# Statistics of the second token group ahead of a weight split, and the softplus's small operations on GpSimd

## The chip, the cores and the metric

The kernel runs on all 8 cores of one Trainium2 chip. Each core takes one of 8 batch entries and computes the whole block for it; the cores don't talk to each other. The metric is the device time of the slowest core in microseconds (us).

## The reference

For each batch entry, x has 1024 tokens of 256 channels. D = 256, H = 384.

```
xn  = layernorm(x)                                  # per token, eps 1e-5
gate = xn Wg^T ; u = xn Wi^T                        # 384 channels
y   = causal depthwise conv of u, 4 taps, + conv_b
ig  = sigmoid(y lru_Wi^T + lru_bi)
rg  = sigmoid(y lru_Wg^T + lru_bg)
alpha = exp(-8 * softplus(lam) * rg)                # lam: one number per channel
beta  = sqrt(1 - alpha^2 + 1e-6)
h_t = alpha_t h_(t-1) + beta_t ig_t y_t             # scan over tokens
hawk = (gelu(gate) * h) Wo^T

xp  = xn of the token before (zero ahead of the first token)
xr  = mu_r xn + (1-mu_r) xp ; xk = mu_k xn + (1-mu_k) xp
ffn = sigmoid(xr W_r) * (relu(xk W_k)^2 W_v)
out = x + hawk + ffn
```

What matters here: xr and xk need the difference of neighbouring tokens, and softplus(lam) is needed once, as 384 numbers, before the first alpha.

## The kernel before

The 1024 tokens of a core are two groups, A and B, of 512. Each engine has its own program, written out by hand as a fixed list of calls (TensorE from line 519, ScalarE from 635, VectorE from 819, GpSimd from 954, the load queue SP from 276); an engine runs its list in order, and waits on semaphores stand where data comes from another engine. There is no planner: the place of a call in the list is its place in time.

Channels lie on the 128 partitions after a transpose, so H = 384 is three channel blocks (c = 0, 1, 2) and D = 256 two. Most products are made from two halves of each operand: a high half, rounded by ScalarE (`round_weight`, line 545, for weights), and a low half, the difference, computed by VectorE (`split_weight`, line 735, for weights; `split_xt`, line 740, and `low`, line 788, for data). A product is three passes, hi x hi, lo x hi and hi x lo (line 317).

What happens around the change, in the order of VectorE's list:

- `statistics`, `variance` and `normalise` (lines 712 to 733) take the layernorm of token tiles. For group A in two halves, with ScalarE's square root between. For group B all four tiles at once (lines 856 to 860): VectorE writes std (variance plus eps, line 859), GpSimd raises it to the power -0.5 (line 965), and VectorE normalises; SP is released by the last normalised tile to load the x of the residual over group B's input.
- `split_weight("Wi")`, `split_xt` and `difference` (lines 829 to 838) feed TensorE's u product and the token mixes. Between them, line 834 takes -|lam| as min(-lam, lam) and lines 835 and 836 halve the two gate biases.
- `mix_k` and `mix_r` (lines 763 to 770) make xk and xr of group A; TensorE's k and r products wait for them.
- `tap` (line 772) is one tap of the convolution for one channel block. The taps of block c wait for ScalarE's `take_u` (line 573), which copies u and starts y.
- `softplus_begin` (line 811), between the taps, takes e = exp(-|lam|) from ScalarE (line 647), and computes q = e / (2 + e) and q^2 in four small operations on 128x3 numbers. `after` (line 706) makes each of them wait for the one ahead.
- `split_weight("Wg")`, the three `high`, `split_weight("lru_Wi")`, the three `low`, and `split_weight("lru_Wg")` at line 855 end the list ahead of group B's statistics.

GpSimd makes constants at the start, then runs `softplus_end` (line 941): a chain of 18 small operations, each waiting for the one before: log1p(e) as a polynomial in q^2, plus max(lam, 0), times -4, which is half_c, the scale and bias of the exponential that gives alpha. Then comes rstd of group B (line 965).

TensorE's list is: some matmuls to keep its clock up, transposes of A, u of A in two halves, k, r and gate of A, input gate of A (line 464), transposes of B (line 347), recurrence gate of A (line 472, the first reader of lru_Wg's low half), u of B, v of A, and then group B's products and the two outputs.

Of the kernel before, what the change touches and what calls it, by code (L numbers as in the profile page):

```python
# [5 lines left out]
ALU = mybir.AluOpType  # L6
# [5 lines left out]
P = 128  # L12
# [46 lines left out]
def hawk_rwkv_block(nc: bass.Bass, x: bass.AP, x_t: bass.AP, weights: bass.AP, params: bass.AP, out_t: bass.AP, D, H):  # L59
# [8 lines left out]
    KD, KH = D // P, H // P  # L68
# [11 lines left out]
    with ExitStack() as ctx:  # L80
        def sb(name, shape, dt=F32):
            return ctx.enter_context(nc.sbuf_tensor(name, shape, dt))

        def sem(name):
            return ctx.enter_context(nc.semaphore(name))
# [24 lines left out]
        half_bi = sb("half_bi", [P, KH])  # L110
        half_bg = sb("half_bg", [P, KH])
        half_c = sb("half_c", [P, KH])
        sp = sb("sp", [P, 8, KH])
        beta_bias = sb("beta_bias", [P, 1])
        eps_bias = sb("eps_bias", [P, 1])
        minus_half = sb("minus_half", [P, TT])
        table_probe = sb("table_probe", [P, 1 + 9])


# [47 lines left out]
        def whole(tile, name):  # L167
            _, k, n = WCOL[name]
            return tile[:, SCOL[name]:SCOL[name] + k * n]
# [5 lines left out]
        def pcol(name, k=0, n=1):  # L175
            at = PCOL[name][0]
            return par[:, at + k:at + k + n]
# [17 lines left out]
        w_hi_ready = {n: sem(f"w_hi_ready_{n}") for n in SPLIT}  # L195
        w_lo_ready = {n: sem(f"w_lo_ready_{n}") for n in SPLIT}
        p_loaded = sem("p_loaded")
        setup_dve = sem("setup_dve")
        bias_ready = sem("bias_ready")
        quotient_ready = sem("quotient_ready")  # L200
        decay_ready = sem("decay_ready")
        setup_act = sem("setup_act")
        setup_pool = sem("setup_pool")
# [340 lines left out]
        def _(act):  # L544
# [86 lines left out]
            def preload_table(function, n):  # L631

                nc.scalar.activation(table_probe[:, 1 + n:2 + n], table_probe[:, 0:1], function)  # L633
# [9 lines left out]
            take_xt(1)  # L643
            round_weight("Wg")
            preload_table(ACT.Exp, 1)
            act.wait_ge(setup_dve, 1)
            nc.scalar.activation(sp[:, 1, :], sp[:, 0, :], ACT.Exp).then_inc(setup_act, 1)
            act.wait_ge(p_loaded, 16)
            for c in range(KH):
# [51 lines left out]
        @block.vector  # L701
        def _(dve):
            V = nc.vector
            done = [0]

            def after(ins):

                done[0] += 1
                ins.then_inc(setup_dve, 1)
                dve.wait_ge(setup_dve, done[0])  # L710

            def statistics(chunk, g, tiles):
                for j in tiles:
                    dve.wait_ge(x_loaded[g][j // HALF], 16)
                    e = V.bn_stats(stats[:, j, :], x_in[g][:, j, :])  # L715
                e.then_inc(stats_ready, 1)
# [7 lines left out]
            def normalise(chunk, g, tiles):  # L724
                t = slice(tiles.start, tiles.stop)
                if g == A:
                    dve.wait_ge(std_ready, chunk + 1)
                    V.reciprocal(rstd[:, t], std[:, t]).then_inc(rstd_ready, 1)
                dve.wait_ge(rstd_ready, chunk + 1)
                for j in tiles:  # L730
                    e = V.tensor_scalar(xn[:, j, :], x_in[g][:, j, :], mean_var[:, j, 0:1], rstd[:, j:j + 1],
                                        ALU.subtract, ALU.mult)
                    e.then_inc(xn_ready, 1)

            def split_weight(name):
                dve.wait_ge(w_hi_ready[name], 1)
                V.tensor_tensor(whole(w_lo, name), raw[name], whole(w_hi, name).bitcast(F32), ALU.subtract
                                ).then_inc(w_lo_ready[name], 1)
# [7 lines left out]
            def difference(taken, now, n):  # L746

                dve.wait_ge(xt_taken, taken)
                if now >= T:
                    dve.wait_ge(r_ready, 1)  # L750
                at = now % T
                V.tensor_tensor(xr[:, :, at:at + n], xt[:, :, 1 + now:1 + now + n], xt[:, :, now:now + n],  # L752
                                ALU.subtract).then_inc(diff_ready, 1)

            def mix(g, dst, mu, ready):

                before = slice(g * T, (g + 1) * T)
                for k in range(KD):
                    e = V.scalar_tensor_tensor(out=dst[:, k, :], in0=xr[:, k, :], scalar=pcol(mu, k),  # L759
                                               in1=xt[:, k, before], op0=ALU.mult, op1=ALU.add)  # L760
                e.then_inc(ready, 1)

            def mix_k(g):
                dve.wait_ge(diff_ready, g + 2)
                if g:
                    dve.wait_ge(k_ready, g)
                mix(g, xk, "mu_k", xk_ready)

            def mix_r(g):
                mix(g, xr, "mu_r", xr_ready)  # L770
# [37 lines left out]
                V.scalar_tensor_tensor(out=acc[g][:, c, t], in0=v_psum[g][:, c, t], scalar=0.5,  # L808
                                       in1=x_res[g][:, c, t], op0=ALU.mult, op1=ALU.add).then_inc(ready, 1)

            def softplus_begin():

                dve.wait_ge(setup_act, 1)
                after(V.tensor_scalar(sp[:, 2, :], sp[:, 1, :], 2.0, None, ALU.add))
                after(V.reciprocal(sp[:, 3, :], sp[:, 2, :]))
                after(V.tensor_tensor(sp[:, 4, :], sp[:, 1, :], sp[:, 3, :], ALU.mult))
                V.tensor_tensor(sp[:, 5, :], sp[:, 4, :], sp[:, 4, :], ALU.mult).then_inc(quotient_ready, 1)

            lam = pcol("lam", 0, KH)
            V.memset(xt[:, :, 0:1], 0.0).then_inc(halo_ready, 1)  # L820
            V.memset(u[:, :, 0:HALO], 0.0).then_inc(halo_ready, 1)
            first, second, every = range(0, HALF), range(HALF, TT), range(TT)
# [7 lines left out]
            split_xt(0, half_tokens[0])  # L830
            dve.wait_ge(halo_ready, 2)
            difference(1, 0, HT)
            dve.wait_ge(p_loaded, 16)
            after(V.scalar_tensor_tensor(out=sp[:, 0, :], in0=lam, scalar=-1.0, in1=lam, op0=ALU.mult, op1=ALU.min))
            V.tensor_scalar(half_bi[:, :], pcol("bi", 0, KH), 0.5, None, ALU.mult).then_inc(bias_ready, 1)
            V.tensor_scalar(half_bg[:, :], pcol("bg", 0, KH), 0.5, None, ALU.mult).then_inc(bias_ready, 1)
            split_xt(1, half_tokens[1])
            difference(XT_A, HT, HT)
            mix_k(A)
            mix_r(A)  # L840
            tap(A, 2, 0)
            softplus_begin()
            tap(A, 2, 1)
            for n in (1, 0):
                tap(A, n, 0)
# [6 lines left out]
            split_weight("lru_Wi")  # L852
            for c in range(KH):
                low(A, c)
            split_weight("lru_Wg")
            statistics(2, B, every)
            variance(2, every)
            dve.wait_ge(var_ready, 3)
            V.tensor_scalar(std[:, :], mean_var[:, :, 1], EPS, None, ALU.add).then_inc(std_ready, 1)
            normalise(2, B, every)  # L860
            input_gated_A()
            split_xt(2, slice(0, T))
# [42 lines left out]
            for c in range(KH):  # L905
# [3 lines left out]
                                       op0=ALU.add, op1=ALU.mult).then_inc(xbB_ready[c], 1)  # L909
# [20 lines left out]
        @block.gpsimd  # L930
        def _(pool):
            G = nc.gpsimd
            steps = [4]

            def after(ins):

                steps[0] += 1
                ins.then_inc(setup_pool, 1)
                pool.wait_ge(setup_pool, steps[0])

            def softplus_end():

                pool.wait_ge(quotient_ready, 1)
                after(G.tensor_scalar(sp[:, 6, :], sp[:, 5, :], 1.0 / (2 * LOG1P_TERMS + 1), None, ALU.mult))
                for n in range(LOG1P_TERMS - 1, 0, -1):
                    after(G.tensor_scalar(sp[:, 6, :], sp[:, 6, :], 1.0 / (2 * n + 1), None, ALU.add))  # L946
                    after(G.tensor_tensor(sp[:, 6, :], sp[:, 6, :], sp[:, 5, :], ALU.mult))  # L947
                after(G.tensor_scalar(sp[:, 6, :], sp[:, 6, :], 1.0, 2.0, ALU.add, ALU.mult))
                after(G.tensor_tensor(sp[:, 7, :], sp[:, 6, :], sp[:, 4, :], ALU.mult))  # L949
                after(G.tensor_scalar(sp[:, 6, :], pcol("lam", 0, KH), 0.0, None, ALU.max))  # L950
                after(G.tensor_tensor(sp[:, 2, :], sp[:, 7, :], sp[:, 6, :], ALU.add))
                G.tensor_scalar(half_c[:, :], sp[:, 2, :], -4.0, None, ALU.mult).then_inc(decay_ready, 1)

            G.memset(ident[:, :], 0.0).then_inc(setup_pool, 1)
            pool.wait_ge(setup_pool, 1)
            G.affine_select(out=ident[:, :], in_=ident[:, :], compare_op=ALU.not_equal, fill=1.0, base=0,
                            pattern=[[-1, P]], channel_multiplier=1).then_inc(setup_pool, 1)
            G.memset(minus_half[:, :], -0.5).then_inc(setup_pool, 1)  # L958
            G.memset(table_probe[:, 0:1], 0.0)
            G.memset(eps_bias[:, :], EPS)  # L960
            G.memset(beta_bias[:, :], 1 + 2.0 ** -20).then_inc(setup_pool, 1)
            pool.wait_ge(setup_pool, 4)
            softplus_end()
            pool.wait_ge(std_ready, 3)
            G.tensor_tensor(rstd[:, :], std[:, :], minus_half[:, :], ALU.pow).then_inc(rstd_ready, 1)
# [46 lines left out]
```

## Time and profile before

| | |
|---|---|
| time, three runs | 86.45, 86.58, 95.39 us (median 86.58) |
| the profiled execution's own time | 86.98 us |
| span of the profiled core (the slowest, core 6) | 85.2 us |
| spans of all cores | 83.8 to 85.2 us |
| granted TensorE clock | 0.993 to 1.000 |
| busy of the span: TensorE, VectorE, ScalarE, GpSimd | 92%, 84%, 73%, 15% |

The profiled execution's own time is 1.8 us longer than its span; the rest lies around the first and the last instruction. The run at 95.39 was disturbed and is not compared with. Engines in the rows: PE is TensorE, DVE is VectorE, ACT is ScalarE, POOL is GpSimd, SP is the load queue. A busy TensorE counts matmuls that overlap.

### The profile page before, as it was taken

To read this page: it belongs to the slowest core of one execution; us is meant where nothing else is said; L and a number is where in the kernel's file an instruction comes from. 1 tells how busy PE (TensorE), PEld (TensorE's weight loads), DVE (VectorE), ACT (ScalarE), POOL (GpSimd) and SP (SyncE) were. 2 spreads that over 40 slices of the span, in tenths; PEclk is the share of its full clock that TensorE was granted. 3 is DMA by queue.
4 is the path that set the end of the run, shared out by engine and by line. 5 is a ranking of instruction groups with operands and counts; after the bars stand their busy time and mean duration, and the time that the engine had idled before them with its cause. 6 is when DMAs were issued, how large, how long until landed. Compare 5 with 4: busy or idle time off the path is not lost.

```text
span 85.2 us, 991 instructions; the slowest of 8 cores (83.8 to 85.2 us)
## 1 busy us (share of the span) xinstructions
PE 78.4 (92%) x334; PEld 59.4 (70%) x334; DVE 71.8 (84%) x119; ACT 61.8 (73%) x85; POOL 13.0 (15%) x29
## 2 busy tenths in 40 slices
PE   2999697999999997999999999999999999999930
PEld 2999496444778884888874688888888864688710
DVE  0376499999999958699849999999999999999930
ACT  6013996969798745997989999999999999126000
POOL 3000000069888841000000000000000000000000
PEclk9999999999999999999999999999999999999999
DMA  1987000587661108950000000000000000000194
GB/s 12 295 166 250 23 0 0 123 229 194 173 216 51 72 0 113 394 174 0 0 0 0 0 8 0 0 0 0 0 0 0 0 0 0 0 0 0 52 284 157
DMA packets 3140, 6.36 MB, mean 75 GB/s; under 512 B 448, under 2 KB 704, under 8 KB 3136
## 3 DMA queue, kind: packets, MB, share of 16 engines
q1 hardware_dynamic: 3136, 6.31, 26.8%
q8 instruction: 2, 0.03, 0.1%
q14 instruction: 2, 0.02, 0.1%
HBM read 5.26 MB, written 1.05 MB: 74 GB/s over the span
## 4 chain that ended last, share of the span: by engine, by line
PE 57%; POOL 13%; DVE 10%; DMA 8%; issue 4%; POOLq 1%; ACT 1%; SPq 1%; DVEq 0%
PE psA L311 23%; PE psB L311 19%; DMA z<-weights 8%; POOL sp L947 5%; PE psB L498 5%; PE psC L498 5%; POOL sp L946 4%; PE psC L311 4%; DVE xk L759 2%; DVE xr L759 2%; PE psC L352 2%; DVE xt_lo L743 2%; DVE xr L752 1%; POOL sp L949 1%; POOLq L80 1%
## 5 line engine op out<-in xcount | busy, mean ns | idle before, releaser
L778 DVE SCALAR_TENSOR_TENSOR y<-u,par,y 128x512 f32<-128x512 f32 x18 | 12.7, 745 | 1.6 <-ACT y L580 1.5
L633 ACT ACT_TABLE_LOAD x9 | 11.5, 1283 | 0.9 <-PEq L1004 0.7
L311 PE MATMUL psA<-xt_hi,w_hi 128*128 128x256 f32 (+1 forms) x24 | 7.2, 367 | 0.8 <-ACT w_hi L547 0.8
L311 PE MATMUL psB<-ident 128*128 128x128 f32 x28 | 6.0, 398 | 1.5 <-POOL minus_half L958 1.5
L311 PE MATMUL psA<-y_hi,w_hi 128*128 128x512 f32 x18 | 7.1, 395 | 0.0
L311 PE MATMUL psA<-xt_lo,w_hi 128*128 128x512 f32 (+1 forms) x28 | 7.1, 346 | 0.0
L311 PE MATMUL psA<-y_hi,w_lo 128*128 128x512 f32 x18 | 7.0, 389 | 0.0
L311 PEld LDWEIGHTS psB<-ident 128*128 128x128 f32 x28 | 5.7, 309 | 1.5 <-POOL minus_half L958 1.5
L311 PE MATMUL psA<-xt_hi,w_lo 128*128 128x256 f32 (+1 forms) x24 | 6.6, 342 | 0.0
L311 PEld LDWEIGHTS psA<-xt_hi,w_hi 128*128 128x128 f32 x24 | 3.8, 188 | 2.2 <-ACT w_hi L547 1.0
L715 DVE BATCH_NORM_STATS2 stats<-x_in 128x6 f32<-128x256 f32 x8 | 2.9, 414 | 2.7 <-DMA x_in<-x 2.7
L311 PEld LDWEIGHTS psA<-xt_lo,w_hi 128*128 128x128 f32 x28 | 4.6, 188 | 0.7
L311 PE MATMUL psA<-y_lo,w_hi 128*128 128x512 f32 x18 | 5.1, 389 | 0.0
L618 ACT ACTIVATE alpha<-a,half_c 128x512 f32<-128x512 f32 x6 | 4.9, 817 | 0.2
L311 PE MATMUL psB<-y_hi,w_hi 128*128 128x512 f32 x18 | 4.8, 391 | 0.0
L311 PE MATMUL psB<-y_hi,w_lo 128*128 128x512 f32 x18 | 4.8, 390 | 0.0
L947 POOL TENSOR_TENSOR sp<-sp 128x3 f32<-128x3 f32 x6 | 4.5, 753 | 0.5
L311 PEld LDWEIGHTS psA<-xt_hi,w_lo 128*128 128x128 f32 x24 | 3.8, 188 | 0.9 <-issue 0.2
L311 PE MATMUL psB<-y_lo,w_hi 128*128 128x512 f32 x18 | 4.4, 389 | 0.0
L699 ACT ACTIVATE y_hi<-z 128x512 fp32r<-128x512 f32 x3 | 1.8, 634 | 3.6 <-DVE z L916 3.6
L311 PE MATMUL psC<-xk,w_full 128*128 128x512 f32 x8 | 3.7, 601 | 0.5 <-DVE xk L759 0.5
L911 DVE TENSOR_TENSOR_SCAN hb<-alpha,hb 128x512 f32<-128x512 f32 x3 | 3.9, 1284 | 0.1
(131 smaller groups left out, 195.1 us busy)
## 6 DMA issues: line engine op xcount, KB each, us to landing
x_in<-x SPq DMA_DIRECT2D x4, 256.0 KB, 3.0
x_in<-x_t SPq DMA_DIRECT2D x2, 512.0 KB, 4.9
z<-weights SPq DMA_DIRECT2D x2, 384.0 KB, 7.2
w_full<-weights SPq DMA_DIRECT2D x3, 256.0 KB, 2.6
out_t<-acc SPq DMA_DIRECT2D x3, 256.0 KB, 3.2
a<-weights SPq DMA_DIRECT2D x1, 576.0 KB, 4.4
hb<-weights SPq DMA_DIRECT2D x1, 576.0 KB, 4.6
w_full<-weights SPq DMA_DIRECT2D x1, 384.0 KB, 4.0
```

The source lines that it names most:

```text
L311: return nc.tensor.matmul(dst, lhs, rhs, start=start, stop=stop)
L352: last = nc.tensor.transpose(xt_psum[2][:, k, j * P:(j + 1) * P], xn[:, j, k * P:(k + 1) * P], ident[:, :])
L498: return nc.tensor.matmul(v_psum[g][:, c, :], weight(tile, "Wo", k, c * P, (c + 1) * P), rhs[g][:, k, :], start=False, stop=stop, skip_gro ...
L618: nc.scalar.activation(alpha[g][:, c, :], a2[g][:, c, :], ACT.Exp, scale=half_c[:, c:c + 1], bias=half_c[:, c:c + 1]).then_inc(alpha_ready, 1)
L633: nc.scalar.activation(table_probe[:, 1 + n:2 + n], table_probe[:, 0:1], function)
L699: nc.scalar.activation(z_hi[B][:, c, :], z[B][:, c, :], ACT.Copy).then_inc(zB_hi_ready[c], 1)
L715: e = V.bn_stats(stats[:, j, :], x_in[g][:, j, :])
L759: e = V.scalar_tensor_tensor(out=dst[:, k, :], in0=xr[:, k, :], scalar=pcol(mu, k), in1=xt[:, k, before], op0=ALU.mult, op1=ALU.add)
L778: V.scalar_tensor_tensor(out=y[:, c, :], in0=u[:, c, at:at + T], scalar=pcol("conv_w", c * TAPS + n), in1=y[:, c, :], op0=ALU.mult, op1=AL ...
L911: V.tensor_tensor_scan(hb[B][:, c, :], alpha[B][:, c, :], hb[B][:, c, :], hb[A][:, c, T - 1:T], ALU.mult, ALU.add).then_inc(hB_ready[c], 1)
L946: after(G.tensor_scalar(sp[:, 6, :], sp[:, 6, :], 1.0 / (2 * n + 1), None, ALU.add))
L947: after(G.tensor_tensor(sp[:, 6, :], sp[:, 6, :], sp[:, 5, :], ALU.mult))
```

## The change

VectorE no longer does anything for the softplus or the biases. GpSimd computes -|lam| as lam - 2 max(lam, 0) in two operations, then halves the two biases, and after ScalarE's exponential does the four operations of the quotient itself, the reciprocal as a power of -1 (with a new constant tile, minus_one). `split_weight("lru_Wg")` moves from ahead of group B's statistics to behind std. VectorE's wait for the parameters moves from ahead of the small operations to ahead of mix_k.

```
@@ ScalarE
             preload_table(ACT.Exp, 1)
-            act.wait_ge(setup_dve, 1)
+            act.wait_ge(minus_lam_ready, 1)
             nc.scalar.activation(sp[:, 1, :], sp[:, 0, :], ACT.Exp).then_inc(setup_act, 1)
@@ VectorE
-            def softplus_begin():
-
-                dve.wait_ge(setup_act, 1)
-                after(V.tensor_scalar(sp[:, 2, :], sp[:, 1, :], 2.0, None, ALU.add))
-                after(V.reciprocal(sp[:, 3, :], sp[:, 2, :]))
-                after(V.tensor_tensor(sp[:, 4, :], sp[:, 1, :], sp[:, 3, :], ALU.mult))
-                V.tensor_tensor(sp[:, 5, :], sp[:, 4, :], sp[:, 4, :], ALU.mult).then_inc(quotient_ready, 1)
...
             difference(1, 0, HT)
-            dve.wait_ge(p_loaded, 16)
-            after(V.scalar_tensor_tensor(out=sp[:, 0, :], in0=lam, scalar=-1.0, in1=lam, op0=ALU.mult, op1=ALU.min))
-            V.tensor_scalar(half_bi[:, :], pcol("bi", 0, KH), 0.5, None, ALU.mult).then_inc(bias_ready, 1)
-            V.tensor_scalar(half_bg[:, :], pcol("bg", 0, KH), 0.5, None, ALU.mult).then_inc(bias_ready, 1)
             split_xt(1, half_tokens[1])
             difference(XT_A, HT, HT)
+            dve.wait_ge(p_loaded, 16)
             mix_k(A)
             mix_r(A)
             tap(A, 2, 0)
-            softplus_begin()
             tap(A, 2, 1)
...
             for c in range(KH):
                 low(A, c)
-            split_weight("lru_Wg")
             statistics(2, B, every)
             variance(2, every)
             dve.wait_ge(var_ready, 3)
             V.tensor_scalar(std[:, :], mean_var[:, :, 1], EPS, None, ALU.add).then_inc(std_ready, 1)
+            split_weight("lru_Wg")
             normalise(2, B, every)
@@ GpSimd
+            def halve_biases():
+                G.tensor_scalar(half_bi[:, :], pcol("bi", 0, KH), 0.5, None, ALU.mult).then_inc(bias_ready, 1)
+                G.tensor_scalar(half_bg[:, :], pcol("bg", 0, KH), 0.5, None, ALU.mult).then_inc(bias_ready, 1)
+
+            def softplus_begin():
+
+                pool.wait_ge(p_loaded, 16)
+                after(G.tensor_scalar(sp[:, 0, :], pcol("lam", 0, KH), 0.0, -2.0, ALU.max, ALU.mult))
+                G.tensor_tensor(sp[:, 0, :], sp[:, 0, :], pcol("lam", 0, KH), ALU.add).then_inc(minus_lam_ready, 1)
+
             def softplus_end():
 
-                pool.wait_ge(quotient_ready, 1)
+                pool.wait_ge(setup_act, 1)
+                after(G.tensor_scalar(sp[:, 2, :], sp[:, 1, :], 2.0, None, ALU.add))
+                after(G.tensor_tensor(sp[:, 3, :], sp[:, 2, :], minus_one[:, :], ALU.pow))
+                after(G.tensor_tensor(sp[:, 4, :], sp[:, 1, :], sp[:, 3, :], ALU.mult))
+                after(G.tensor_tensor(sp[:, 5, :], sp[:, 4, :], sp[:, 4, :], ALU.mult))
                 after(G.tensor_scalar(sp[:, 6, :], sp[:, 5, :], 1.0 / (2 * LOG1P_TERMS + 1), None, ALU.mult))
...
             G.memset(eps_bias[:, :], EPS)
+            G.memset(minus_one[:, :], -1.0)
             G.memset(beta_bias[:, :], 1 + 2.0 ** -20).then_inc(setup_pool, 1)
             pool.wait_ge(setup_pool, 4)
+            softplus_begin()
+            halve_biases()
             softplus_end()
```

## Rows read from the trace of the kernel before

**Rows 1.** The chain that ended last, in order of time: start us, us, what.

```profile
34.15 6.15 PE psA L311 x27
...
81.78 0.42 DVE acc L808
```

**Rows 2.** Waits of TensorE, whole span: who waited for whom, us, times, longest.

```profile
PE psB L311 <- POOL minus_half L958: 1.5, 1, 1.5
PE psA L311 <- ACT w_hi L547: 0.8, 1, 0.8
PE psC L352 <- DVE xn L731: 0.5, 1, 0.5
PE psC L311 <- DVE xk L759: 0.5, 1, 0.5
```

**Rows 3.** Timeline of TensorE: start, us, engine, line, operation, [idle before <-releaser].

```profile
14.88 3.67 PE L311 MATMUL psC<-xk,w_full 128*128 128x512 f32 x8 [0.49 <-DVE xk L759]
...
32.84 1.31 PE L352 MATMUL psC<-ident,xn 128*128 128x128 f32 x8 [0.51 <-DVE xn L731]
```

**Rows 4.** Timeline of VectorE, 11 to 50 us.

```profile
11.66 0.16 DVE L834 SCALAR_TENSOR_TENSOR sp<-par 128x3 f32<-128x3 f32 x1
...
12.00 0.69 DVE L743 TENSOR_TENSOR xt_lo<-xt,xt_hi 128x512 fp32r<-128x512 f32 x1
...
13.32 1.42 DVE L759 SCALAR_TENSOR_TENSOR xk<-xr,par,xt 128x512 f32<-128x512 f32 x2
...
16.64 0.16 DVE L814 TENSOR_SCALAR sp<-sp 128x3 f32<-128x3 f32 x1
...
17.32 3.40 DVE L778 SCALAR_TENSOR_TENSOR y<-u,par,y 128x512 f32<-128x512 f32 x5
...
27.82 1.35 DVE L737 TENSOR_TENSOR w_lo<-hb,w_hi 128x1152 fp32r<-128x1152 f32 x1
29.09 1.40 DVE L715 BATCH_NORM_STATS2 stats<-x_in 128x6 f32<-128x256 f32 x4
...
30.94 0.17 DVE L859 TENSOR_SCALAR std<-mean_var 128x4 f32<-128x4 f32 x1
32.27 1.38 DVE L731 TENSOR_SCALAR xn<-x_in,mean_var,rstd 128x256 f32<-128x256 f32 x4 [1.17 <-POOL rstd L965]
...
44.44 4.06 DVE L778 SCALAR_TENSOR_TENSOR y<-u,par,y 128x512 f32<-128x512 f32 x6 [0.62 <-ACT y L580]
```

**Rows 5.** Timeline of GpSimd, 17 to 33 us.

```profile
17.58 0.59 POOL L944 TENSOR_SCALAR sp<-sp 128x3 f32<-128x3 f32 x1 [15.95 <-DVE sp L817]
...
28.05 1.18 POOL L949 TENSOR_TENSOR sp<-sp 128x3 f32<-128x3 f32 x1
29.31 0.23 POOL L950 TENSOR_SCALAR sp<-par 128x3 f32<-128x3 f32 x1
...
29.91 0.23 POOL L952 TENSOR_SCALAR half_c<-sp 128x3 f32<-128x3 f32 x1
31.19 1.05 POOL L965 TENSOR_TENSOR rstd<-std,minus_half 128x4 f32<-128x4 f32 x1 [1.05 <-DVE std L859]
```

**Rows 6.** Timeline of ScalarE, 13 to 17 us.

```profile
13.23 0.19 ACT L647 ACTIVATE sp<-sp 128x3 f32<-128x3 f32 x1
14.26 0.60 ACT L577 ACTIVATE u<-psA 128x512 f32<-128x512 f32 x1 [0.84 <-PE psA L311]
...
15.89 0.79 ACT L580 ACTIVATE y<-psA,par 128x512 f32<-128x512 f32 x1
```

**Rows 7.** Loads: two issues on SP's timeline, and sizes with us to landing.

```profile
2.10 0.43 SPq L279 DMA_DIRECT2D par<-params  x1
...
22.02 0.80 SPq L274 DMA_DIRECT2D x_in<-x  x2
...
x_in<-x SPq DMA_DIRECT2D x4, 256.0 KB, 3.0
...
par<-params SPq DMA_DIRECT2D x1, 14.0 KB, 6.8
```

More of the change, by code:

```diff
@@ L116, in hawk_rwkv_block @@
         minus_half = sb("minus_half", [P, TT])
+        minus_one = sb("minus_one", [P, KH])
         table_probe = sb("table_probe", [P, 1 + 9])
@@ L197, in hawk_rwkv_block @@
         p_loaded = sem("p_loaded")
-        setup_dve = sem("setup_dve")
         bias_ready = sem("bias_ready")
-        quotient_ready = sem("quotient_ready")
+        minus_lam_ready = sem("minus_lam_ready")
         decay_ready = sem("decay_ready")
@@ L703, in _ @@
             V = nc.vector
[L704 to L710, printed above, removed]
             def statistics(chunk, g, tiles):
@@ L809, in finish @@
                                        in1=x_res[g][:, c, t], op0=ALU.mult, op1=ALU.add).then_inc(ready, 1)
-            def softplus_begin():
-                dve.wait_ge(setup_act, 1)
-                after(V.tensor_scalar(sp[:, 2, :], sp[:, 1, :], 2.0, None, ALU.add))
-                after(V.reciprocal(sp[:, 3, :], sp[:, 2, :]))
-                after(V.tensor_tensor(sp[:, 4, :], sp[:, 1, :], sp[:, 3, :], ALU.mult))
-                V.tensor_tensor(sp[:, 5, :], sp[:, 4, :], sp[:, 4, :], ALU.mult).then_inc(quotient_ready, 1)
-            lam = pcol("lam", 0, KH)
             V.memset(xt[:, :, 0:1], 0.0).then_inc(halo_ready, 1)
```

## The prediction

> **What bounds the kernel now.** I read the profile's page first, then the spans of the cores, the chain of waits, TensorE's waits, and last the timelines of each engine from 9 to 36 us. The reader is to see the following. The chain that ended last runs on TensorE without a break from 34.15 us to the final products; the last piece is VectorE's finish at 81.78 [rows 1]. Before that TensorE is idle for other engines at only four places in the whole span [rows 2]: 1.5 us at the start and 0.8 us for the high half of Wi, which the change does not touch, then 0.49 us before group A's k product and 0.51 us before group B's transposes [rows 3]. So all that an edit on VectorE or GpSimd can give back is 0.49 + 0.51 = 1.00 us, whatever it takes off those engines; everything behind the transposes only moves with them.
>
> The first idle place waits for xk: VectorE's mix_k ends at 13.32 + 1.42 = 14.74, and TensorE starts 0.14 later. The second waits for group B's normalised tokens: std at 30.94, GpSimd's rstd (a power of -0.5) 31.19 to 32.24, the first normalise at 32.27, TensorE at 32.84, 0.57 later [rows 1, 3, 4, 5]. GpSimd's long softplus chain stands in the chain of waits too, but it ended at 29.91 + 0.23 = 30.14, and rstd then waited 1.05 us for std [rows 5]; so it is not what ends last there.
>
> **Part 1: three small operations leave VectorE ahead of mix_k.** The negated |lam| at L834 and the two half biases at L835 and L836 take 11.66 to 12.00, until the next subtraction starts: 0.34 us [rows 4]. Everything after, mix_k with it, moves by that, so the k product starts at 14.88 - 0.34 = 14.54. TensorE is free from 14.88 - 0.49 = 14.39, so all of the 0.34 is gained and 0.15 of idle time stays. The products r, gate A and input gate A follow without a stop (TensorE's only waits are those four). Their operands come ahead: Wg's low half sits behind the taps and moves with part 2. TensorE is then free for the transposes at 32.33 - 0.34 = 31.99. SP's loads released by xr, k and r move up by the same third of a microsecond and stay in their order.
>
> **Part 2: the other four leave VectorE among the taps.** L814 to L817 take 16.64 to 17.32 = 0.68 us [rows 4]. With 0.34 from part 1 the tap behind them could start 1.02 earlier, at 16.30, but it needs channel block 1 of u, which ScalarE finishes at 15.89 + 0.79 = 16.68 [rows 6]; ScalarE is bound there by the u product, which does not move. So it starts at about 16.70, and 17.32 - 16.70 = 0.62 us is what VectorE keeps through taps, roundings and low halves.
>
> **Part 3: the statistics go ahead of lru_Wg's low half.** That subtraction takes from 27.82 to 29.09, 1.27 us [rows 4]. Statistics start at 27.82 - 0.62 = 27.20, and std starts at 30.94 - 0.62 - 1.27 = 29.05 and is ready at about 29.22. The subtraction, now behind std, runs 29.13 to 30.40. Its readers are the recurrence gate of A, which comes after the transposes, and a much later tanh, so it is off the path. Group B's x for the statistics is loaded at 22.02 with 3.0 us to landing [rows 7]; with 0.34 off it is there some 2 us ahead.
>
> What is late next is rstd. Its 1.05 us is known only with VectorE idle [rows 4, 5]; beside the moved subtraction it is not. The nearest rows: a GpSimd multiply that met such a 1.27 us subtraction began at 28.05 and ended at 29.23, 0.14 after VectorE's next instruction started; the first of the chain, begun at 17.58 beside a tap, ended at 18.17, some 0.17 after that tap; beside the statistics the same size takes 0.23 [rows 4, 5]. So GpSimd waits for the end of a VectorE instruction with two inputs. Bounds: unhindered, rstd is done at 29.25 + 1.05 = 30.30 and normalise starts behind the subtraction at 30.40; held until 30.40 and then 1.05, it is done at 31.45 and normalise starts at 31.48. Or GpSimd begins first and the subtraction waits: 30.30 + 1.27 = 31.57, normalise at 31.60. With 0.57 to TensorE and its own 31.99 the transposes start at 31.99, 32.05 or 32.17 against 32.84: a gain of 0.85, 0.79 or 0.67. I take the middle one, as the row at 28.05 shows it. The three lie close because TensorE itself becomes the bound.
>
> **Part 4: what GpSimd gets.** Eight operations: two for -|lam|, two half biases, and the add, the power of -1, and two multiplies of the quotient (one memset more is 0.1 us at the start). The parameters land at 2.10 + 6.8 = 8.9 us [rows 7]. From 17.58 on (the chain's first and last rows stand there, of 18 operations) GpSimd finishes about one of them for each VectorE instruction with two inputs, some 0.15 us after it [rows 4, 5]. By that count the first four end at about 9.5, 10.6, 11.2 and 11.8. ScalarE wants -|lam| at 13.23 [rows 6]: 2.6 us of cover (without it, a later exponential would eat the 0.84 us that ScalarE stands idle behind it). The biases are wanted only by the tanh behind the input gate's product. The exponential is ready at 13.42; the add then ends at 13.78, the power, let in at 14.30, at 15.35 if three columns cost the 1.05 of the four in rstd, the two multiplies at 15.8 and 16.4. The 18 steps behind them began at 17.58; now they begin at 16.5. From there one per VectorE instruction, and the last few unhindered beside the statistics, brings half_c to about 27.6, ahead of std at 29.22 by 1.6 us. A power of -1 is not in the trace. From below, it costs what a free small operation does, 0.23; from above, I allow one of rstd's price per column, 3 x 1.05 = 3.2 us. At either end the chain is done before 30.0, where rstd may begin without moving the transposes past 32.2. I take 1.05, the nearest row.
>
> **Sum.** 0.34 at k and 0.45 more at the transposes, 0.79 together. Behind the transposes TensorE, ScalarE and VectorE all start from them, and keep their distances. So the profiled execution goes from 86.98 (span 85.2) to 86.19 (span 84.4). The undisturbed runs shown have a median 0.40 below that execution (86.58), and I carry this over: 85.79, or 85.8 us, 0.9% faster. A measurement of this kernel can tell about 2% from no change (84.85 and 88.31), so this counts as no change.
>
> [...] VectorE's taps show no delay by GpSimd: six without it take 4.06 us, 0.68 each, five beside it 3.40, also 0.68 [rows 4]. [...]
>
> **Rivals.** (1) The power of -1 holds VectorE. Let in at 14.30, between mix_k and mix_r, it stops mix_r for 1.05 us; the taps behind then start at 17.33, as before, and part 2's 0.62 is gone. k still gains 0.34. Std is ready at 29.84, rstd or the subtraction ends at about 32.1, the transposes start at 32.7: 0.1 gained, 86.9, or 86.5 against the median. For it: nothing in the trace rules out a hold by an operation of a microsecond. Against: no small one holds anything.
> (2) Every GpSimd operation that reads holds VectorE for its free length, and the change comes out slower. Place: the stretch from 9.6 us to mix_k. Three or four operations of 0.2 come in there, 0.8, against the 0.34 removed; this decides from 0.09 us per operation on. xk is 0.46 later than before; the power and two multiplies add 1.45 after that, so the taps are 1.2 late, std comes at 31.0, rstd holds the subtraction off until 32.1, it ends at 33.4, and the transposes start at 33.97: 1.1 lost, 88.1, or 87.7 against the median. Against it speak the equal taps.
> (3) The change frees VectorE, but GpSimd's chain is now the gate: if the power cost over 4.7 us, half_c would end past 31.2, and each microsecond more is one microsecond lost; at 6 us, 88.3 and 87.9 against the median. The bound of 3.2 stands against it.
>
> **How the numbers follow.** The forecast, with its three orders of rstd (85.7 to 85.9, and 0.2 of scatter about that): 0.73. Rival 1 (86.5): 0.12. Rival 2 (87.7): 0.06. Rival 3 (87.9 and beyond): 0.05. What I do not see, half of it a loss: 0.04. The range from 85.3 to 86.8 holds the forecast and rival 1, and leaves out some 0.15 to 0.2. Faster by over 2% needs 1.73 us where only 1.00 us of TensorE's waits is there: 0.02. Slower by over 2% is a part of rivals 2 and 3 and the unseen: 0.05. Within 2%: 0.93.
>
> **What would show it.** The k product at about 14.5 with 0.15 us of idle before it (step 1); the second tap at 16.7, waiting for ScalarE (step 2); std at 29.05, the subtraction behind it, rstd ending near 31.4 and the transposes at 32.0 to 32.2 with under 0.2 idle (step 3); half_c done before 29 and no mix_r or tap longer than before (step 4). The prediction is wrong if mix_r or a tap shows a gap as long as a GpSimd operation, if rstd waits for half_c instead of std, if the exponential waits for -|lam|, or if TensorE gets new waits behind the transposes.

## The result, and the profile after

The changed kernel takes 85.95 us (median of 19 executions) against 86.31 us for the kernel before; the ratio is 0.9948, with a 95% interval of [0.9928, 0.9967]. By this ratio it is 0.5% or 0.45 us faster. The time lies inside the range and, by the 2% that count, it is no change; the forecast was 0.79 us. The profile shown is that of core 0, the slowest, with a span of 84.0 us and a granted clock of 0.996. In some executions the cores of one die or of both have a lower granted clock and take some per cent longer (in the changed kernel's execution of 93.69 us two cores have 0.856 and 0.853, and spans of 91.9 and 91.6 us); ratios and mean spans here leave these out, and as all executions of the runs f1 to f3 and nine of ten of g1 are such, f1 to f3 are read by rows of VectorE and GpSimd alone, and g1 by a core at full clock and by its one other time.

The chain that ended last, as in [rows 1]:

```profile
12.24 0.02 DVEq L756
12.26 0.06 issue
12.32 1.43 DVE xk L751 x2
...
25.19 6.30 PE psB L311 x27
31.49 1.10 PE psC L352 x8
32.59 6.29 PE psA L311 x27
...
50.70 6.30 PE psB L311 x27
57.00 6.30 PE psA L311 x27
...
80.77 0.42 DVE acc L800
```

TensorE's waits, as in [rows 2], and its two places of [rows 3]:

```profile
PE psB L311 <- POOL minus_half L951: 1.5, 1, 1.5
PE psC L343 <- DVE xn L723: 0.7, 1, 0.7
PE psB L343 <- DVE xn L723: 0.7, 1, 0.7
PE psC L311 <- DVE xk L751: 0.2, 1, 0.2
```

```profile
13.88 3.67 PE L311 MATMUL psC<-xk,w_full 128*128 128x512 f32 x8 [0.22 <-DVE xk L751]
...
29.23 2.26 PE L311 MATMUL psB<-y_lo,w_hi 128*128 128x512 f32 x9
31.33 1.26 PE L352 MATMUL psC<-ident,xn 128*128 128x128 f32 x8
```

The wait ahead of group B's transposes is gone and that ahead of k is down to 0.22. (The two of 0.7 are group A's transposes, which run ahead of everything that the change touches; on the core profiled before, Wi landed late, at 8.68, ScalarE waited 1.0 for it, and TensorE's wait stood at the u product instead.) The first loads land at different times: VectorE's first low half of xt starts at 9.24 to 10.46 on the cores before, at 9.17 to 9.71 here. So distances are compared, from that low half on (10.46 on the core profiled before, 9.71 on this one). From there to k it was 14.88 - 10.46 = 4.42 and is 13.88 - 9.71 = 4.17, both on all eight cores within 0.01; from k to the transposes it was 32.84 - 14.88 = 17.96 and is 31.33 - 13.88 = 17.45 [rows 3]. That is 0.25 + 0.51 = 0.76 gained, where the forecast had 0.79. But from the transposes to the start of VectorE's finish it was 81.78 - 32.84 = 48.94 [rows 1, 3] and is 80.77 - 31.33 = 49.44: 0.50 lost, and 0.26 is left. The chain shows where: the products of 27 matmuls (the gate products of y) take 6.30 where A's recurrence gate took 6.15 [rows 1]. The first of them in the chain, A's input gate, lies ahead of the transposes; what its 6.30 costs is inside the 17.45.

VectorE, as in [rows 4], then GpSimd, as in [rows 5], and ScalarE, as in [rows 6]:

```profile
9.71 0.69 DVE L735 TENSOR_TENSOR xt_lo<-xt,xt_hi 128x512 fp32r<-128x512 f32 x1
...
11.52 0.68 DVE L744 TENSOR_TENSOR xr<-xt 128x512 f32<-128x512 f32 x1
12.32 1.42 DVE L751 SCALAR_TENSOR_TENSOR xk<-xr,par,xt 128x512 f32<-128x512 f32 x2
13.65 1.41 DVE L751 SCALAR_TENSOR_TENSOR xr<-xr,par,xt 128x512 f32<-128x512 f32 x2
...
15.99 3.40 DVE L770 SCALAR_TENSOR_TENSOR y<-u,par,y 128x512 f32<-128x512 f32 x5 [0.27 <-ACT y L580]
...
28.34 0.17 DVE L837 TENSOR_SCALAR std<-mean_var 128x4 f32<-128x4 f32 x1
28.42 1.35 DVE L729 TENSOR_TENSOR w_lo<-hb,w_hi 128x1152 fp32r<-128x1152 f32 x1
30.71 1.38 DVE L723 TENSOR_SCALAR xn<-x_in,mean_var,rstd 128x256 f32<-128x256 f32 x4 [0.94 <-POOL rstd L961]
```

```profile
7.69 0.25 POOL L927 TENSOR_SCALAR sp<-par 128x3 f32<-128x3 f32 x1 [6.03 <-DMA par<-params]
...
13.25 1.23 POOL L934 TENSOR_TENSOR sp<-sp,minus_one 128x3 f32<-128x3 f32 x1
...
27.32 0.24 POOL L945 TENSOR_SCALAR half_c<-sp 128x3 f32<-128x3 f32 x1
28.60 2.08 POOL L961 TENSOR_TENSOR rstd<-std,minus_half 128x4 f32<-128x4 f32 x1 [1.04 <-DVE std L837]
```

```profile
12.48 0.19 ACT L647 ACTIVATE sp<-sp 128x3 f32<-128x3 f32 x1
13.53 0.60 ACT L577 ACTIVATE u<-psA 128x512 f32<-128x512 f32 x1 [0.86 <-PE psA L311]
...
15.16 0.79 ACT L580 ACTIVATE y<-psA,par 128x512 f32<-128x512 f32 x1
```

Read them so: the second tap waits for ScalarE (0.27), which ends its y at 15.16 + 0.79 = 15.95. The subtraction (w_lo, 1.27 until the next instruction could start, as in [rows 4]) stands behind std; rstd, begun beside it, takes 2.08 instead of 1.05, and ends at 30.68, 0.99 after the subtraction does (28.42 + 1.27 = 29.69). The power of -1 takes 1.23 between mix_k and mix_r, which keep their 1.42 and 1.41; the five taps keep their 3.40. Half_c is done at 27.56, 0.95 ahead of the end of std. The subtraction ahead of mix_k, at 11.52 here, starts as follows in the kernel before, on core 6:

```profile
12.60 0.68 DVE L752 TENSOR_TENSOR xr<-xt 128x512 f32<-128x512 f32 x1
```

### The profile page after: what moved, and what is told of

Read it like the earlier page. It is cut to its first block, busy times and chain, and to the rows that moved or that the text cites. A ratio compares the mean times of both kernels' runs of the same rounds, so it can differ in the third digit from the quotient of the medians.

```text
span 84.0 us, 994 instructions; the slowest of 8 cores (83.4 to 84.0 us)
## 1 busy us (share of the span) xinstructions
PE 77.6 (92%) x334; PEld 58.4 (70%) x334; DVE 71.1 (85%) x112; ACT 61.9 (74%) x85; POOL 17.0 (20%) x38
## 3 DMA queue, kind: packets, MB, share of 16 engines
HBM read 5.26 MB, written 1.05 MB: 75 GB/s over the span
## 4 chain that ended last, share of the span: by engine, by line
PE 80%; DVE 9%; DMA 4%; ACT 2%; issue 1%; DVEq 0%
PE psB L311 32%; PE psA L311 28%; PE psC L311 8%; PE psB L498 5%; PE psC L498 5%; DMA x_in<-x 4%; DVE stats L707 2%; DVE xk L751 2%; DVE xt_lo L735 2%; DVE xr L744 1%; PE psC L352 1%; ACT w_hi L547 1%; DVE xn L723 1%; ACT std L552 1%; ACT xt_hi L560 1%
## 5 line engine op out<-in xcount | busy, mean ns | idle before, releaser
L311 PE MATMUL psB<-ident 128*128 128x128 f32 x28 | 5.1, 358 | 1.5 <-POOL minus_half L951 1.5
L311 PEld LDWEIGHTS psB<-ident 128*128 128x128 f32 x28 | 4.9, 269 | 1.5 <-POOL minus_half L951 1.5
L939 POOL TENSOR_SCALAR sp<-sp 128x3 f32<-128x3 f32 x6 | 5.3, 875 | 0.5
L552 ACT ACTIVATE std<-mean_var,eps_bias 128x2 f32<-128x2 f32 x2 | 0.6, 297 | 4.7 <-DVE mean_var L713 4.7
L311 PE MATMUL psB<-xt_hi,w_lo 128*128 128x512 f32 x10 | 4.0, 396 | 0.0
```

The costliest lines, as they stand in the source:

```text
L311: return nc.tensor.matmul(dst, lhs, rhs, start=start, stop=stop)
L552: nc.scalar.activation(std[:, half_tiles[n]], mean_var[:, half_tiles[n], 1], ACT.Sqrt, bias=eps_bias[:, 0:1]).then_inc(std_ready, 1)
```

## The experiments

**Where the 0.50 us went.** The addresses here are those in the built programs of these runs, in bytes. In the changed kernel the new tile minus_one, of 12 bytes, lies at 71712, where table_probe lay before, and every tile declared behind it lies 32 bytes further than before: xt_hi at 92512 where it was at 92480, y_hi at 147872 where it was at 147840. Among what moved are the halves of y and of zA (y_hi, y_lo, zA_hi, zA_lo), which are the moving operand of the slow products (the right-hand one in the program's matmul calls), while the weights, the stationary or left-hand operand, kept their place (w_hi at 16512, w_lo at 39040). Theory 1: that is the loss. Theory 2: the loss comes from what runs beside the products, or from the clock. Of the four kernels e1 to e4, e1, e3 and e4 have every instruction of the changed kernel, e2 every one of the kernel before:

```
e1  the changed kernel:       -        minus_one = sb("minus_one", [P, KH])      (ahead of table_probe)
                              +        minus_one = sb("minus_one", [P, KH])      (behind zA_lo)
e2  the kernel before:        +        spare = sb("spare", [P, KH])              (behind minus_half)
e3  the changed kernel:       +        spare = sb("spare", [P, KH])              (behind minus_one)
e4  e1:                       +        spare1 = sb("spare1", [P, 16])            (ahead of xt_hi)
                              +        spare2 = sb("spare2", [P, 16])            (ahead of y)
```

> The changed kernel with its one new tile declared last, so that every tile keeps the address of the kernel before; no instruction differs. Theory 1 (the new tile of 12 bytes moved all later tiles by 32 bytes, y_hi, y_lo and zA_hi from a multiple of 128 bytes to 32 past it, and TensorE reads them slower): the four gate products go from 6.30 us back to 6.12 to 6.17, the two outputs from 4.20 to 4.10, and the time falls by 4 x 0.15 + 0.1 = 0.7 us, to about 85.2, ratio to the kernel before 0.987. Theory 2 (the products are slower because of what now runs beside them, or of the clock): they stay at 6.30 and the ratio at 0.995.

> The kernel before with an unused tile of 12 bytes at the place of the new tile. Theory 1 (addresses): the four gate products take 6.30 us, and the time rises by 0.6 to 0.7, ratio 1.007. Theory 2 (what runs beside them): 6.12 to 6.17 and a ratio of 1.000.

> The changed kernel with a second unused tile: y_hi, y_lo, zA_hi at 64 past a multiple of 128 bytes, xt_hi, xt_lo, xk_lo, xr_lo at a multiple of 128. If a multiple of 64 is enough: gate products 6.12 to 6.17, products of xt unchanged at 4.20 for 18, time 85.2. If it has to be 128: gate products stay at 6.30, the products of xt go from 4.20 to 4.10 (18) and from 2.80 to 2.73 (12), time about 85.5. Theory 2: nothing moves, 85.95.

> The changed kernel with the new tile last and two unused tiles that put all of xt_hi, xt_lo, xk_lo, xr_lo, y_hi, y_lo, zA_hi and zA_lo at multiples of 128 bytes. Theory 1: gate products 6.12 to 6.17, 18 products of xt 4.10 instead of 4.20, 12 of them 2.73 instead of 2.80; some 0.4 us below the kernel with only y in place, about 84.8, ratio 0.982. Theory 2: 85.95, ratio 0.995.

The chain of e1 on its slowest core, 7, and of e2 on core 0:

```profile
25.82 6.17 PE psB L311 x27
31.99 1.11 PE psC L352 x8
33.10 6.15 PE psA L311 x27
39.25 4.20 PE psB L311 x18
...
51.08 6.16 PE psB L311 x27
57.24 6.12 PE psA L311 x27
...
80.74 0.42 DVE acc L800
```

```profile
34.01 6.29 PE psA L312 x27
...
52.12 6.30 PE psB L312 x27
58.42 6.30 PE psA L312 x27
```

e1: 85.66 us against 86.58, ratio 0.9897 [0.9863, 0.9932]. e2: 86.74 against 86.58, ratio 1.0034 [1.0009, 1.0058]. The rows go both ways as theory 1 has it; the price in the time is smaller than its 0.7. On the profiled cores, from the first low half of xt to the last finish's end, it is 72.08 us before, 71.82 changed and 71.16 in e1: 0.92 gained with the addresses of before, 0.26 without. Spans say the same: the median core's span, averaged over the executions, is 84.21 before and 84.67 in e2 (+0.46), 83.79 changed and 83.28 in e1 (-0.51). In e2 a part of the price is hidden: A's input gate ends later, but TensorE's wait ahead of the transposes shrinks from 0.51 to 0.36 for it, and k to transposes stays at 17.95. Theory 2 is out: e2 runs nothing new, and has 6.30.

e3 has 85.83 (0.9916 [0.9877, 0.9955]) and e4 85.83 (0.9904 [0.9868, 0.9941]). My rule of 128 bytes fell with e4: xt became fast there (18 matmuls in 4.08 to 4.13), but y, also at a multiple of 128, stayed at 6.29. In e3, y took 6.18 to 6.20 and xt 4.09 to 4.13, which neither half of its expectation had. What fits all of them is the distance from the rounded weights (at byte 16512) to the moving tile, modulo 256: 0 is fast (y before and in e1, at 147840; xt in e3 and e4, at 92544); 32 and 128 (y in the changed kernel and e2, and in e4) and 192 and 224 (xt before, and in the changed kernel) are slow; 64 (y in e3) lies between. But the weights had not moved yet, so the place alone could also count.

```
e5  e4:   +        spare0 = sb("spare0", [P, 32])    (ahead of w_hi: all of it 128 bytes further)
e6  e1:   +        spare1 = sb("spare1", [P, 16])    (ahead of xt_hi)
          +        spare2 = sb("spare2", [P, 48])    (ahead of y)
```

> The changed kernel with every tile from the weights on 128 bytes further than in e4_all_128: rounded weights at a multiple of 256, xt_hi, xt_lo, xk_lo, xr_lo at a multiple of 256, y_hi, y_lo, zA_hi at 128 past one. So far the fast products are those whose moving tile and weights both lie 128 past a multiple of 256. Theory 1a (it is the distance of the two that counts, a multiple of 256): products of xt fast (18 in 4.10, 12 in 2.73), gate products slow, 6.30. Theory 1b (the moving tile must lie 128 past a multiple of 256, wherever the weights are): gate products 6.12 to 6.17, products of xt 4.20 and 2.80.

> The changed kernel with all moving tiles of the split products, and the rounded weights, 128 bytes past a multiple of 256. Theory 1a and 1b both: gate products 6.12 to 6.17, 18 products of xt in 4.10, 12 in 2.73; about 0.3 to 0.4 us below e1_minus_one_last, 85.3, ratio to the kernel before 0.985. If only one of the two kinds of tiles can be fast at a time, one of them stays slow and the time stays at 85.6.

The chain of e5, core 0, where w_hi lies at 16640, xt_hi at 92672 and y_hi at 148096:

```profile
32.59 6.27 PE psA L314 x27
38.86 4.08 PE psB L314 x18
...
56.76 6.30 PE psA L314 x27
63.06 2.73 PE psB L314 x12
```

Theory 1a holds: xt, now at a multiple of 256 like the weights, is fast; y, at 128 past one, is slow. In e6 the weights are back at 16512 and y_hi stays at 148096, and there B's input gate takes 6.12 instead of 6.30: with the same place of y, the distance counts. (e5 has one time, 86.11.) In e6 both xt and y are fast (27 in 6.12 to 6.18, 18 in 4.08 to 4.13, 12 in 2.72), and yet it isn't faster than e1: 85.76, ratio 0.9879 [0.9829, 0.9929], median core 83.33 against 83.28. It misses the 85.3 that was expected. Its ScalarE and TensorE, on core 0, show the larger part of why:

```profile
66.40 1.06 ACT L600 ACTIVATE ksq<-ksq 128x1024 f32<-128x1024 f32 x1
```

```profile
67.61 3.67 PE L313 MATMUL psB<-ksq,w_full 128*128 128x512 f32 x8
```

Group B's v product starts 0.15 after ScalarE ends the square of k at 67.46. The pieces of the chain from A's recurrence gate to B's r product add up to 35.47 us in e6 and 35.89 in e1, both on core 0, so TensorE is 0.4 faster; but from the transposes to v it is 36.86 against 36.99, since v waits. In e1 v starts 0.20 after ScalarE's square (68.03 after 67.83), in the changed kernel 0.48 (68.74 after 68.26). So ScalarE's list is the next bound behind the transposes, some 0.05 us under TensorE's in e1 and 0.3 in the changed kernel. The transposes give the rest: in e6 they start 17.41 to 17.43 after k, in e1 17.28 to 17.38, since TensorE, free sooner there, waits for VectorE's normalised tokens (they start 0.56 after the first normalise on the four cores read, as in the kernel before, where they waited).

**What each part brings, at the addresses of before.**

```
d1  the kernel before, line 855 moved:   -            split_weight("lru_Wg")
                                         ...
                                         +            split_weight("lru_Wg")      (behind std, line 859)
d2  e1, the same line moved back ahead of statistics(2, B, every)
f1  e1, the same line moved on, behind normalise(2, B, every)
```

> The kernel before with the low half of lru_Wg moved behind std and nothing else (same addresses). Std is ready at 31.1 - 1.27 = 29.84 on the profiled core's clock, the subtraction ends at 31.02. Theory 1 (the subtraction keeps GpSimd's power waiting): rstd takes some 2.1 us and ends about 1.0 after the subtraction, the transposes come 0.2 us earlier, with 0.3 us of idle time left before them, ratio 0.998. Theory 2 (the power runs beside it in 1.05): normalise starts right behind the subtraction, the transposes without a wait, 0.5 us gained, ratio 0.994.

> The changed kernel with the addresses of before (as e1_minus_one_last) and the low half of lru_Wg back ahead of group B's statistics: parts 1, 2 and 4 alone. Rstd then meets no subtraction and takes 1.05. By the prediction's working k comes as early as in e1, normalise 0.62 earlier than before, and the transposes wait some 0.2 us for it: 0.2 slower than e1, ratio 0.992. Theory 2 (the move brings nothing, the other parts all): the same as e1, 0.990. Theory 3 (the move brings most of it): 0.995 or above.

> e1_minus_one_last with the low half of lru_Wg moved once more, behind group B's normalise. Rstd then meets no subtraction: 1.05 instead of 2.07, and normalise starts 1 us earlier. Theory 1 (at the transposes TensorE is the bound, as the prediction worked out, and GpSimd's waiting costs nothing): the transposes start as in e1, no wait before them in either, the time is that of e1, 85.66. Theory 2 (rstd's waiting costs time): up to 0.5 us faster, 85.2.

GpSimd's rstd and TensorE at the transposes, core 0, in d1 and then in d2:

```profile
28.93 2.08 POOL L965 TENSOR_TENSOR rstd<-std,minus_half 128x4 f32<-128x4 f32 x1 [0.77 <-DVE std L858]
...
31.61 1.32 PE L352 MATMUL psC<-ident,xn 128*128 128x128 f32 x8 [0.28 <-DVE xn L731]
```

```profile
30.12 1.04 POOL L961 TENSOR_TENSOR rstd<-std,minus_half 128x4 f32<-128x4 f32 x1 [1.33 <-DVE std L838]
...
31.75 1.32 PE L352 MATMUL psC<-ident,xn 128*128 128x128 f32 x8 [0.16 <-DVE xn L723]
```

d1: 86.33 against 86.59, ratio 0.9961 [0.9929, 0.9993], with 0.28 of wait left, where 0.3 was expected. d2: 85.70, ratio 0.987 [0.9811, 0.9928]; the wait view has 0.16 and 0.17 ahead of the transposes on two cores and none on the other six, but on all eight they start 17.49 to 17.61 after k, where e1 has 17.28 to 17.38. So the other parts alone bring what e1 brings, within the intervals; that the move adds about 0.2 is in the rows, and not resolved in the time. The parts don't add up: each shortens the same wait. In f1 rstd took 1.04, and normalise started 1.33 after std, instead of 2.36 in f2, where the subtraction stands ahead; with a granted clock of 0.97 on that core, TensorE's rows show nothing of a gain or its lack, and which theory of f1 holds for the time stays open. In e1 the wait view has no wait ahead of the transposes that f1 could have shortened.

**How much cover GpSimd's chain has.** f2, f3 and g1 are e1 with the line of the power of -1 twice, and five times in f3 and g1 (the same result each time, so only the chain is longer). Cover is the time by which the chain can end later without moving anything else.

> e1_minus_one_last with the power of -1 done twice. The extra one costs 1.2 to 1.4 us of GpSimd's chain beside VectorE's taps. Half_c ended 1.0 us ahead of std there, and rstd waited for the subtraction after that, 2.1 us of cover. Theory 1: half_c 1.2 to 1.4 later, rstd ends where it did, mix_r and the taps keep their length, time as e1, 85.66. [...]

> e1_minus_one_last with the power of -1 done five times, four extra, some 5.3 us more of GpSimd's chain (rival 3 of the prediction). Theory 1 (half_c becomes the gate of rstd): half_c ends at some 33.4 on a core where it ended at 28.06, rstd 1.05 later, the transposes wait 3.2 us, time 88.9. Theory 2 (GpSimd's chain is off the path however long): 85.66.

> The kernel of f3_five_powers once more, where TensorE's clock is full. From f3's rows of GpSimd and VectorE: with k at 13.65, half_c ends at 30.38 and rstd follows at once, normalise starts at 31.53 instead of some 30.4, and the transposes can start 0.57 later, at 32.10. In e1 they start 17.3 after k, so at 30.97. Theory 1 (half_c is the gate of rstd by now): a wait of 1.1 us ahead of the transposes, time 85.66 + 1.1 = 86.8, ratio 1.002. Theory 2 (TensorE doesn't wait for it): 85.66, ratio 0.990.

f2, VectorE and GpSimd on core 5:

```profile
12.14 1.41 DVE L751 SCALAR_TENSOR_TENSOR xk<-xr,par,xt 128x512 f32<-128x512 f32 x2
13.47 1.41 DVE L751 SCALAR_TENSOR_TENSOR xr<-xr,par,xt 128x512 f32<-128x512 f32 x2
14.79 0.75 DVE L770 SCALAR_TENSOR_TENSOR y<-u,par,y 128x512 f32<-128x512 f32 x1
```

```profile
13.07 1.23 POOL L934 TENSOR_TENSOR sp<-sp,minus_one 128x3 f32<-128x3 f32 x1
14.38 1.21 POOL L935 TENSOR_TENSOR sp<-sp,minus_one 128x3 f32<-128x3 f32 x1
```

Two powers lie across mix_k, mix_r and the first tap; the mixes keep their 1.41, and the next instruction of VectorE follows without a gap. Each power ends 0.80 to 0.83 after a VectorE instruction has started (13.47 and 14.79); the third of g1's five, begun while VectorE waited for ScalarE, takes 0.85 in all. So the rows read as if a power waits for the end of a VectorE instruction and the next one then runs beside it undelayed. rstd ended where it would have (2.07, held by the subtraction). g1, VectorE and TensorE on core 7, at full clock:

```profile
31.38 1.38 DVE L723 TENSOR_SCALAR xn<-x_in,mean_var,rstd 128x256 f32<-128x256 f32 x4 [2.12 <-POOL rstd L965]
```

```profile
31.94 1.31 PE L352 MATMUL psC<-ident,xn 128*128 128x128 f32 x8 [1.02 <-DVE xn L723]
```

The transposes now wait 1.02 us, as theory 1 of g1 has it with 1.1. Its one time is 86.30, where 86.8 was expected; the median core has 84.35, 1.1 above e1's 83.28. My 3.2 us for f3 were wrong: four more powers make half_c only 3.1 later, not 5.3 (30.38 with k at 13.65 in f3, 27.03 with k at 13.39 in f1, core 5 of both), since the rest of the chain slides into the statistics, where an operation takes 0.2 instead of 0.6; and some 2 us of the 3.1 are cover.

## Why the prediction was right, and where it was not

The time lay in the range and in the likeliest case's class, but the forecast of 0.79 us was 0.34 above the 0.45 measured; with the addresses of before (e1) the gain is 0.89. None of the signs of being wrong that the prediction names showed, and the prediction still missed a loss of half a microsecond; that the time fell into the range all the same is owed to the width of the range.

- **Part 1, k.** Worked out as 0.34; measured 0.25, on all cores and in e1 too. The subtraction ahead of mix_k starts at 11.52 and mix_k 0.80 later; before it was 0.72 (12.60 and 13.32 on the core profiled). VectorE's wait for the parameters, satisfied for some 4 us (they landed at 7.69), now stands there, directly ahead of mix_k's own wait for the difference, and the chain has a piece of VectorE's queue (L756) and 0.06 of issue that the chain of before has not. I had moved it at no cost. No run leaves this wait out, so the cause is read from the rows.
- **Part 2, taps.** The second tap waits for ScalarE's y, as said, 0.27 where 0.4 was worked out.
- **Part 3, statistics and rstd.** As worked out, the middle one of the three orders: rstd is held by the subtraction (2.08), ends 0.99 after it, and TensorE itself is the bound at the transposes. d1 and d2 show the two halves apart. That the gain from k to the transposes is 0.51 against 0.45 is luck in part, as two errors cancel. I had TensorE free for the transposes at the end of the products ahead (32.33 before), but it starts them at 31.33, 0.16 before these end at 29.23 + 2.26 = 31.49; and A's input gate is 0.13 to 0.16 slower by its address (6.30 against 6.14 to 6.17 in e1). With the addresses of before the gain there is 0.57 to 0.68 (e1, all cores), so the idle time of 0.51 was no cap.
- **Part 4, GpSimd.** The power of -1 took 1.23 (1.05 taken). -|lam| was done at 8.23, 4 us ahead of ScalarE. Half_c came 0.95 ahead of std where 1.6 was worked out; the cover is larger than that, since rstd is held by the subtraction behind std anyway, as f2 and g1 show.
- **The sum's last step failed.** "Behind the transposes TensorE, ScalarE and VectorE all start from them, and keep their distances": the distance to the end grew from 48.94 to 49.44. The products themselves grew, the four gate products from between 6.12 and 6.18 to 6.30 each. The new constant was priced in part 4 as one memset of 0.1 us at the start; its price was its address. e1 and e2 show it from both sides: 0.5 us of span. Without it the working would have fallen 0.1 short of the gain, not 0.34 above it.
- **Rivals 1 and 2** (GpSimd holds VectorE) are refuted by the rows: no gap in mix_k, mix_r or a tap, beside one power or two. In these rows GpSimd waits behind VectorE: rstd takes 2.08 and ends 0.99 after the subtraction, where it takes 1.05 in the kernel before. VectorE does not wait behind GpSimd in them: in f2 a power runs from 13.07 to 14.30 across the start of mix_r at 13.47, and mix_r starts 1.33 after mix_k, as in the kernel before, where GpSimd did nothing there.
- **Rival 3** (GpSimd's chain as the gate) is real as a mechanism, and far off: it took four extra powers to make the transposes wait 1.02 us. Its price was too high: it had the kernel with one power of 6 us 1.3 slower than the kernel before, and g1, whose five take 6.07 together, has 86.30 against 86.42.

## What to carry to other kernels

The new tile of 12 bytes moved every tile behind it by 32 bytes, and that cost 0.5 us of span here; so put a new tile last, or compare the durations of untouched products before crediting or blaming the edit. Count the bound engine's own waits first: they show about how much an edit elsewhere can give (1.00 us here, and 0.16 more, as TensorE started the transposes that much before the matmuls ahead had ended), and parts that shorten the same wait don't add. Behind the bound look for the next one: e6 made TensorE 0.4 us faster and won nothing, since ScalarE stood 0.05 us under it at one place and VectorE about as close at another.

## What the runs showed of the hardware that was not expected

The time of TensorE's products of fp32r tiles (the type of the rounded halves) depends here on the distance in memory between the weights (the stationary operand) and the moving tile. At a multiple of 256 bytes, group B's input gate, 27 matmuls of 512 columns, takes 6.12 us (0.227 each); at 32 and 128 past a multiple 6.30 (0.233), 3% more; at 64 past one, 6.18, each the same on all eight cores. B's u product, 18 matmuls, takes 4.08 to 4.13 at a multiple and 4.20 at 192 and 224 past one. The k product, of plain fp32 tiles, takes 3.67 at 0, 192 and 224 alike. The granted clock is 0.99 to 1.00 in all of them. What in the memory causes it was not tried, nor were distances other than 0, 32, 64, 128, 192 and 224 past a multiple of 256, nor places of the weights other than the two. The addresses, with the distance to w_hi past a multiple of 256 in brackets, and the times of B's u product and of B's input gate over the eight cores:

| kernel | w_hi | xt_hi | B's u, us | y_hi | B's input gate, us |
|---|---|---|---|---|---|
| before, e1 | 16512 | 92480 (192) | 4.20 | 147840 (0) | 6.12 |
| changed, e2 | 16512 | 92512 (224) | 4.20 | 147872 (32) | 6.30 |
| e3 | 16512 | 92544 (0) | 4.09 to 4.13 | 147904 (64) | 6.18 |
| e4 | 16512 | 92544 (0) | 4.08 to 4.13 | 147968 (128) | 6.30 |
| e5 | 16640 | 92672 (0) | 4.08 to 4.13 | 148096 (128) | 6.30 |
| e6 | 16512 | 92544 (0) | 4.08 | 148096 (0) | 6.12 |

The matmuls at the head of TensorE's list (psB<-ident, 28 of them) take 579 ns for the first, then 421 each, and 275 later, from 6.59 us on core 0 of the kernel before and from 7.48 on core 6, at a granted clock of 1.00; that the clock stays up because of them is the author's reading, as no run leaves them out.

The best version measured is e1 (0.9897), the changed kernel with the new tile last; d2, which leaves the subtraction where it was, can't be told from it.
